# A decoder kernel on eight cores: TensorE's covered waits are left out by a table

## What was changed

Two things are done to TensorE's waits, and nothing to its matmuls, their order, or the banks. A table names, for a part and a semaphore (or for the bank's turn), the tiles or steps where the wait is left out, because the waits that stay cover it. In a few parts a wait is dropped by hand (`k_out` in the heads' `scores` and `values`, `q_out` in the wide `scores`) or moved, so that a load or the value's wait stands ahead of the other. The table takes out 107 waits. The waits of other engines stay.

```diff
+COVERED = {
+    ("prepare", "fourier", "four_loaded"): (2,),
+    ("prepare", "fourier", "turn"): (3,),
+    ("prepare", "heads", "turn"): (0, 1),
+    ("prepare", "heads_scales", "w_quant"): (0,),
+    ("prepare", "peaks", "turn"): (0,),
...
+    (ALIBI, "scores_0", "turn"): (2, 3),
+    (ALIBI, "scores_1", "turn"): (2, 3),
+    (ALIBI, "values", "h_q_out"): (0,),
+    (ALIBI, "weighed", "h_p_out"): (2,),
+    (ALIBI, "weighed", "h_v_out"): (0, 1, 3),
...
+    (WIDE, "scores", "wa_k_out"): (2,),
...
+    (CROSS, "scores", "h_q_out"): (3,),
...
+    (CROSS, "weighed", "h_v_out"): (0, 1, 2, 3),
...
+    (EXPERTS, "down", "ex_hl_out"): (2, 3),
+    (EXPERTS, "down", "sw_lo"): (0, 1, 4),
+    (EXPERTS, "down", "turn"): (0, 1, 2, 3),
+    (EXPERTS, "gate_up", "ex_hidden"): (4, 10),
+    (EXPERTS, "gate_up", "ex_xl_out"): (12, 24, 36),
+    (EXPERTS, "gate_up", "sw_lo"): (0, 2, 3, 5, 6, 7, 8, 9, 11),
+    (EXPERTS, "turned", "ex_hidden"): (1, 2, 3, 4, 7, 8, 11, 12, 14, 16, 17, 19),
+    (EXPERTS, "turned", "ex_hl_out"): (6, 9, 13, 18),
+    (EXPERTS, "turned", "turn"): (0, 1, 2, 3),
...
+def need(e, step, sem, value):
+
+    phase, part, number = step
+    if number not in COVERED.get((phase, part, sem.name), ()):
+        e.wait_ge(sem, value)
+
+
 def enter(k, eng, ph, role, u):
     users = TURNS[bank_of(ph, role, u)]
     turn = users.index((ph, role, u))
-    if turn > 0:
+    if turn > 0 and u not in COVERED.get((ph, role, "turn"), ()):
         before, its_role, tile = users[turn - 1]
         eng.wait_ge(*k.left[before, its_role](tile))
...
         if part == "scores":
             enter(k, e, ph, "scores_0", u)
             enter(k, e, ph, "scores_1", u)
-            e.wait_ge(s.q_out, base + u + 1)
-            e.wait_ge(s.k_out, base + u + 1)
+            need(e, (ph, part, t), s.q_out, base + u + 1)
...
         if part == "values":
-            e.wait_ge(s.k_out, base + u + 1)
-            e.wait_ge(s.q_out, base + u + 1)
-            if t == 0:
-                e.wait_ge(k.loaded["a0_vo"], 16)
+            if t == 0 and not cross:
+                need(e, (ph, part, t), k.loaded["a0_vo"], 16)
+            need(e, (ph, part, t), s.q_out, base + u + 1)
...
         if part == "weighed":
-            e.wait_ge(s.p_out, 2 * (base + u + 1))
-            e.wait_ge(s.v_out, base + u + 1)
+            need(e, (ph, part, t), s.v_out, base + u + 1)
+            need(e, (ph, part, t), s.p_out, 2 * (base + u + 1))
...
         if part == "scores":
-            e.wait_ge(s.q_out, u + 1)
-            e.wait_ge(s.k_out, u + 1)
-            e.wait_ge(s.ctx[u], 48)
+            need(e, (ph, part, u), s.ctx[u], 48)
+            need(e, (ph, part, u), s.k_out, u + 1)
...
             u, unit = divmod(i, NU)
             if u == 0:
-                e.wait_ge(k.w_lo_done, slices((unit + 1) * KC * 2 * FE))
+                need(e, (where, part, i), k.w_lo_done, slices((unit + 1) * KC * 2 * FE))
             if unit < 2:
                 enter(k, e, ph, ("units_0", "units_1")[unit], u)
             else:
-                e.wait_ge(s.hidden, i - 1)
+                need(e, (where, part, i), s.hidden, i - 1)
             if unit == 0:
-                e.wait_ge(s.xl_out, u + 1)
+                need(e, (where, part, i), s.xl_out, u + 1)
```

More of the change, by code:

```diff
@@ L339, in bank_of @@
     return next(bank for bank, users in enumerate(TURNS) if (ph, role, u) in users)
+COVERED = {
[4 more added lines that the diff above has]
+    ("prepare", "peaks", "turn"): (0,),
+    (ALIBI, "qk", "a0_small_loaded"): (0,),
+    (ALIBI, "qk", "filled"): (0,),
+    (ALIBI, "scores_0", "turn"): (2, 3),
[3 more added lines that the diff above has]
+    (ALIBI, "weighed", "h_v_out"): (0, 1, 3),
+    (WIDE, "keys", "turn"): (2,),
+    (WIDE, "qk", "wa_xt_out"): (0, 3),
+    (WIDE, "rows", "turn"): (2, 3),
+    (WIDE, "scores", "wa_k_out"): (2,),
+    (WIDE, "values", "wa_xt_out"): (0,),
+    (WIDE, "weighed", "wa_v_out"): (0, 1, 2, 3),
+    (FFN, "hidden", "turn"): (0, 1, 2, 3),
+    (FFN, "rows", "turn"): (0, 1, 2, 3),
+    (FOURIER, "coefs", "turn"): (0, 1, 2, 3),
+    (FOURIER, "turned", "late_loaded"): (0,),
+    (CROSS, "mixed", "turn"): (0, 1, 2, 3),
+    (CROSS, "scores", "h_q_out"): (3,),
+    (CROSS, "scores_0", "turn"): (0, 1, 2),
+    (CROSS, "scores_1", "turn"): (0, 1, 2, 3),
+    (CROSS, "weighed", "h_v_out"): (0, 1, 2, 3),
[8 more added lines that the diff above has]
+    (EXPERTS, "turned", "turn"): (0, 1, 2, 3),
+    (EXPERTS, "units_0", "turn"): (0,),
+    (EXPERTS, "units_1", "turn"): (0,),
+    (ROUTING, "logits", "ex_xl_out"): (0,),
+    (ROUTING, "rows", "turn"): (0, 1, 2, 3),
+}
+def need(e, step, sem, value):
+    phase, part, number = step
+    if number not in COVERED.get((phase, part, sem.name), ()):
+        e.wait_ge(sem, value)
 def enter(k, eng, ph, role, u):
@@ L547, in tensor @@
         if part == "fourier":
-            e.wait_ge(k.loaded["four"], 16)
+            need(e, ("prepare", part, i), k.loaded["four"], 16)
             enter(k, e, "prepare", "fourier", i)
@@ L564, in tensor @@
         if part == "heads_turned":
-            e.wait_ge(s_q, 4 * (i + 1))
+            need(e, ("prepare", part, i), s_q, 4 * (i + 1))
             enter(k, e, "prepare", "heads", i)
@@ L573, in tensor @@
         if part == "heads_scales":
-            e.wait_ge(s_q, 8)
+            need(e, ("prepare", part, i), s_q, 8)
             enter(k, e, "prepare", "scales", 0)
@@ L580, in tensor @@
         if part == "ffn_turned":
-            e.wait_ge(s_fam, 5)
+            need(e, ("prepare", part, i), s_fam, 5)
             enter(k, e, "prepare", "peaks", 0)
@@ L585, in tensor @@
         if part == "ffn_spread":
-            e.wait_ge(s_fws, 2)
+            need(e, ("prepare", part, i), s_fws, 2)
             e.matmul(peaks[:, P:P + 2], k.ones[0:2, :], peak_diag[0:2, :], start=True, stop=True).then_inc(s_gm, 1)
@@ L747, in tensor @@
         if part == "o_turned":
-            e.wait_ge(cs.o_out if cross else s.o_norm, u + 1)
+            need(e, (ph, part, t), cs.o_out if cross else s.o_norm, u + 1)
             for c in range(KC):
@@ L754, in tensor @@
             enter(k, e, ph, "mixed", u)
-            e.wait_ge(cs.rounded, u + 1)
+            need(e, (ph, part, t), cs.rounded, u + 1)
             for c in range(KC):
@@ L759, in tensor @@
         if part == "qk":
-            e.wait_ge(loaded[u], in_place)
+            need(e, (ph, part, t), loaded[u], in_place)
             if cross:
-                e.wait_ge(cs.dequant, u + 1)
+                need(e, (ph, part, t), cs.dequant, u + 1)
                 for c in range(KC):
@@ L768, in tensor @@
                 if t == 0:
-                    e.wait_ge(k.loaded["a0_qk"], 16)
+                    need(e, (ph, part, t), k.loaded["a0_qk"], 16)
             for dst, wt in ((low(u), None if cross else k.a0["wq"]), (high(u), wk)):
@@ L781, in tensor @@
             u, half = divmod(t, 2)
-            e.wait_ge(s.exped, 2 * (base + u) + half + 1)
+            need(e, (ph, part, t), s.exped, 2 * (base + u) + half + 1)
             for n in range(4):
@@ L787, in tensor @@
         if part == "o_projected":
-            e.wait_ge(s.ot_out, base + u + 1)
+            need(e, (ph, part, t), s.ot_out, base + u + 1)
             for c in range(KC):
@@ L794, in tensor @@
         if part == "x_projected":
-            e.wait_ge(cs.xt_out, u + 1)
+            need(e, (ph, part, t), cs.xt_out, u + 1)
             for c in range(KC):
@@ L1053, in tensor @@
             enter(k, e, ph, "keys", u)
-            e.wait_ge(s.xt_out, u + 1)
             if u == 0:
-                e.wait_ge(k.loaded["c0"], 16)
+                need(e, (ph, part, u), k.loaded["c0"], 16)
+            need(e, (ph, part, u), s.xt_out, u + 1)
             for at, n in ((0, "wq"), (D, "wk")):
@@ L1080, in tensor @@
         if part == "probs":
-            e.wait_ge(s.exped, u + 1)
+            need(e, (ph, part, u), s.exped, u + 1)
             e.transpose(keys_bank(u, P, 2 * P), pr[:], k.ident).then_inc(s.turned, 1)
         if part == "weighed":
-            e.wait_ge(s.pt_out, u + 1)
-            e.wait_ge(s.v_out, u + 1)
+            need(e, (ph, part, u), s.v_out, u + 1)
+            need(e, (ph, part, u), s.pt_out, u + 1)
             for c in range(KC):
@@ L1092, in tensor @@
         if part == "projected":
-            e.wait_ge(s.o_out, u + 1)
+            need(e, (ph, part, u), s.o_out, u + 1)
             for c in range(KC):
@@ L1268, in half_turned @@
         def half_turned(half):
-            e.wait_ge(s.h_rounded, u + 1)
+            need(e, (ph, part, u), s.h_rounded, u + 1)
             for n in range(NF // 2):
@@ L1275, in tensor @@
             enter(k, e, ph, "rows", u)
-            e.wait_ge(s.rounded, u + 1)
+            need(e, (ph, part, u), s.rounded, u + 1)
             for c in range(KC):
@@ L1292, in tensor @@
         if part == "projected":
-            e.wait_ge(s.ht_out, 2 * (u + 1))
```

(22 more changed lines are left out.)

## What the kernel has to compute

```python
x = _layernorm(x + _L0_attn_ref(x, ...))    # ALIBI: 16 heads of 16, biased by distance
x = _layernorm(x + _L0_xattn_ref(x, ...))   # WIDE: one head of 256 over a context and x itself
x = _layernorm(x + _L0_ffn_ref(x, ...))     # FFN: rows and weights rounded to 8 bits, gelu
x = _layernorm(x + _L1_attn_ref(x, ...))    # FOURIER: rows and running sums in a Fourier basis
x = _layernorm(x + _L1_xattn_ref(x, ...))   # CROSS: 16 heads, rounded projections, a mask
x = _layernorm(x + _L1_ffn_ref(x, ...))     # ROUTING and EXPERTS, below

def _L1_ffn_ref(x, Wr, Wg, Wu, Wd, Sg, Su, Sd, Wsg):
    probs = jax.nn.softmax(x @ Wr, axis=-1)
    routing_weights, selected = jax.lax.top_k(probs, 2)
    C = einsum('tk,tke->te', routing_weights, one_hot(selected, 8))
    expert_out = vmap(swiglu)(Wg, Wu, Wd)            # all 8 experts, 176 wide
    moe_out = einsum('te,eth->th', C, expert_out)
    return moe_out + sigmoid(x @ Wsg) * swiglu(x, Sg, Su, Sd)   # shared: 704 wide
```

## Baseline

| | |
|---|---|
| time, median of 3 runs | 222.28 us (221.17 to 223.27) |
| profiled execution, its own time | 223.19 us |
| span in its trace, slowest core | 220.9 us (all cores: 217.8 to 220.9) |
| TensorE matmuls busy | 197.4 us, 89% of the span, 1723 instructions |
| VectorE, ScalarE, GpSimd busy | 158.8, 133.7, 91.6 us |
| chain that ended last, TensorE's share | 68% |
| the chain's share of "issue" | 4% |

### Profiler output for the unedited kernel

How to read it: one execution, slowest core, us unless ns; L and a number is a source line. 1 busy time by engine, 2 the same in 40 slices (tenths; PEclk the granted TensorE clock), 3 DMA queues, 4 the chain that set the end, 5 groups by cost and what they waited for, 6 DMA issues and landing times.

```text
span 220.9 us, 4824 instructions; the slowest of 8 cores (217.8 to 220.9 us)
## 1 busy us (share of the span) xinstructions
PE 197.4 (89%) x1723; PEld 151.1 (68%) x1723; DVE 158.8 (72%) x479; ACT 133.7 (61%) x311; POOL 91.6 (41%) x132
## 2 busy tenths in 40 slices
PE   6497999999988796788979799999999999999990
PEld 6486887988866554465666657677777777677780
DVE  2029898997689889999989967889247665573632
ACT  2022958999878986485598969577971425323310
POOL 2015514934554772955555519557431140310101
PEclk9999999999999999999999969999999999999998
DMA  6999993140770411431111001303000000000000
GB/s 155 323 316 319 350 288 102 42 114 11 161 148 17 111 39 37 75 105 40 37 42 37 0 3 28 86 3 111 3 0 3 0 3 24 0 3 0 24 28 24
DMA packets 9815, 17.73 MB, mean 80 GB/s; under 512 B 1600, under 2 KB 8896, under 8 KB 9280
## 3 DMA queue, kind: packets, MB, share of 16 engines
q1 hardware_dynamic: 9792, 17.43, 27.9%
HBM read 16.90 MB, written 0.52 MB: 79 GB/s over the span
## 4 chain that ended last, share of the span: by engine, by line
PE 68%; DVE 11%; ACT 7%; DMA 5%; issue 4%; POOL 3%; SPq 1%; POOLq 0%; DVEq 0%; ACTq 0%
PE ps L1576 20%; PE ps L1601 10%; PE ps L775 6%; PE ps L743 4%; PE ps L1588 3%; PE ps L784 3%; PE ps L809 3%; DMA h_x_t<-in_x_t 3%; PE ps L818 2%; PE ps L1285 2%; DMA w_staged<-in_experts 2%; PE ps L1060 2%; DVE ff_scales L1247 2%; DVE h_k_masked L930 1%; PE ps L791 1%
## 5 line engine op out<-in xcount | busy, mean ns | idle before, releaser
L1576 PE MATMUL ps<-w_hi,shared 128*128 128x352 f16 x192 | 42.3, 316 | 0.0
L1610 ACT ACTIVATE ex_silu<-ps 128x176 f32<-128x176 f32 x48 | 15.2, 320 | 31.4 <-PE ps L1576 28.0
L642 POOL TENSOR_TENSOR w_lo<-w_staged,w_hi 128x400 f16<-128x400 f32 x32 | 30.2, 953 | 9.5 <-ACT w_staged L637 9.5
L1642 DVE SCALAR_TENSOR_TENSOR shared<-ex_silu,ex_coefs,ps 128x176 f32<-128x176 f32 x48 | 18.7, 391 | 13.0 <-ACT ex_silu L1610 12.8
L990 POOL TENSOR_TENSOR h_scores<-h_scores,h_row_max 128x512 f32<-128x512 f32 x16 | 16.6, 1045 | 21.9 <-DVE h_row_max L897 21.9
L1601 PE MATMUL ps<-w_hi,shared 128*128 128x256 f16 (+1 forms) x136 | 24.9, 273 | 0.0
L1576 PEld LDWEIGHTS ps<-w_hi,shared 128*128 128x128 f16 x192 | 18.0, 98 | 8.9 <-issue 1.4
L1576 PE MATMUL ps<-w_lo,shared 128*128 128x352 f16 x96 | 22.5, 316 | 0.0
L1654 DVE TENSOR_TENSOR shared<-ps,shared 128x512 f16<-128x512 f32 (+1 forms) x20 | 12.0, 602 | 10.2 <-ACT shared L1625 10.1
L1601 PE MATMUL ps<-w_lo,shared 128*128 128x256 f16 (+1 forms) x68 | 18.5, 272 | 0.0
L636 ACT ACTIVATE w_hi<-w_staged 128x400 f16<-128x400 f32 x32 | 17.1, 535 | 0.6 <-DMA w_staged<-in_experts 0.5
(11 more groups left out here) (236 smaller groups left out, 504.0 us busy)
## 6 DMA issues: line engine op xcount, KB each, us to landing
w_staged<-in_experts SPq DMA_DIRECT2D x32, 200.0 KB, 2.5
shared<-in_ffn SPq DMA_DIRECT2D x1, 2048.0 KB, 25.5
shared<-in_four SPq DMA_DIRECT2D x1, 1600.0 KB, 13.3
w_late<-in_late SPq DMA_DIRECT2D x1, 1483.0 KB, 17.2
w_c<-in_c SPq DMA_DIRECT2D x1, 1024.0 KB, 20.3
early<-in_a_qk SPq DMA_DIRECT2D x1, 512.0 KB, 4.9
h_x_t<-in_x_t SPq DMA_DIRECT2D x4, 128.0 KB, 12.1
early<-in_a_vo SPq DMA_DIRECT2D x1, 512.0 KB, 7.8
```

The costliest lines, as they stand in the source:

```text
L642: e.tensor_tensor(k.w_lo[:, cols], we[:, i % STAGED, :], k.w_hi[:, cols], ALU.subtract).then_inc(k.w_lo_done, 1)
L1576: m = e.matmul(unit_bank(i)[:, 0:2 * FE], xt[:, u % 2, a, n, :], gu[c][:, n, unit, :], start=(a + c + n == 0), stop=(a == 1 and n == KC - 1))
L1610: nc.scalar.activation(act[:, i % 2], unit_bank(i)[:, 0:FE], ACT.Silu, scale=LOGIT).then_inc(s.silu, 1)
L1642: e.scalar_tensor_tensor(out=h[:, u % 2, unit * FE:(unit + 1) * FE], in0=act[:, i % 2], scalar=co[:, u % 2, min(unit, E8):min(unit, E8) + ...
```

## Timing with the edit

Change in run time: -0.8%.

| | before | changed |
|---|---|---|
| median, 20 runs each | 223.22 us | 221.41 us |
| range | 221.12 to 224.76 | 220.47 to 224.38 |
| ratio, 95% interval | | 0.992 (0.990 to 0.995) |
| instructions on the profiled core | 4824 | 4710 |
| TensorE matmuls busy | 197.4 us, 89% | 195.1 us, 89% |

The kernel before now has 20 runs and a median of 223.22 us, where the first three had given 222.28 us. So the gain is 1.81 us, and by the interval of the ratio 1.1 to 2.3 us. One of the 20 runs of the changed kernel, and one of 23 later runs of the kernel before, fell into the chip's slower state and are left out of ratios and of counts by core.

What follows compares the result with a forecast made beforehand. Bounds: TensorE itself in the expert stage, and before that its short waits for other engines. 222.28 us less 0.9 us for six to ten starts gave 221.4 us, range 219.0 to 222.8 us.

Steps and rivals of the forecast that it cites:

- Nothing is gained in the expert stage: Expert stage, about 150 us to the end: matmuls run without a gap, met waits pass in their shadow; counted as nothing.
- A wait costs only where TensorE has run dry: At TensorE's starts: a wait can cost something only where TensorE has run dry and starts again.
- the 0.20 us between the two kinds of start: CROSS scores start 0.24 us after release, `weighed` 0.04 us; three waits that go could have cost the 0.20 us left.
- Six to ten starts at 0.05 to 0.2 us, 0.9 us in all: Starts with several waits on the path: six to ten estimated, 0.05 to 0.2 us each, about 0.9 us saved.
- The rival of 214.8 us: Each of the 107 waits costs 0.07 us on the path, giving 214.8 us; no separate chance given.
- The other, that changed start times bring new pauses before 150 us and a time of 223.5 us: Before 150 us: ScalarE and VectorE release TensorE later, two or three added starts of some 0.7 us; no separate chance.

## Looking back

### Why the time was forecast right, and steps of it were not

**The main cause.** The gain of 1.81 us (223.22 to 221.41 us) comes from three starts of TensorE in the CROSS stage, each of which had the wait that is met last on an instruction ahead of the weight load: some 0.43 us from the starts themselves, and about three quarters of the whole from the granted clock, which their longer pauses had let fall. With only the 16 waits of the CROSS scores and of the routing's first transposes left out, the kernel took 221.36 us. With only their order changed, and none left out, it took 221.09 us. With these put back in the changed kernel and all the others still left out, it took 223.48 us, and the kernel before beside it 223.14 us. With all waits of the kernel before in their place and only two extra matmuls in TensorE's longest pause, which keep the clock up, it took 221.81 us.

**"Nothing is gained in the expert stage": right.** 24 matmuls of `gate_up` took 3.58 us before and after. The wait instructions there, 51 ns each, pass in the shadow of the matmuls ahead of them. The forecast put more than half of the table's entries there; it is 45 of the 107 waits, and 50 with the routing's.

**"A wait costs only where TensorE has run dry": right in the main, but for another reason, and not only there.** The forecast gave the 0.20 us between the two kinds of start to the number of waits, three more in one than in the other. It is their order. A wait on an instruction of its own costs nothing while TensorE is still held by the wait on the weight load; if the one that comes last is on the instruction ahead, the next wait instruction and the weight load follow only then. With all four waits kept and the last to come placed on the weight load, the start followed its release by 0.04 us, not by 0.25 us. The start of `weighed` at 135.80 us, which had shown 0.04 us with two waits, is the same case: its last wait was on the weight load already. Nor had TensorE run dry at the scores of the second tile, in the kernel before, when the queries came: they ended at 116.13 us, the matmuls ahead at 116.33 us, and TensorE then stood idle for 0.15 us, because the second wait instruction is recorded only at 116.370 us and the weight load at 116.446 us. With the wait for the queries on the weight load this idle time is gone.

**"Six to ten starts at 0.05 to 0.2 us, 0.9 us in all": the step that was mis-sized.** Two count on the chain (tiles numbered from 0): 0.21 us at the scores of tile 2 (0.25 to 0.04 us after the queries), and 0.22 us at the scores of tile 1, which ended 1.24 us after the matmuls ahead of them and now end 1.02 us after them. The routing's transposes start 0.09 us sooner (idle time 0.24 to 0.15 us), but the scores behind them wait for ScalarE's queries, so this shortens a pause and not the chain. The sum is 0.43 us on these two cores' chains, half of what was forecast; on the cores whose third pause was 0.51 us it is 0.15 us more.

**What the forecast left out: the granted clock.** In the profiled execution of the kernel before it fell from 2.4 to 1.2 GHz on three of eight cores, at about 126 to 131 us, after pauses of 0.68, 0.24 and 0.36 us among TensorE's work. The page showed this as a 6 in the clock line; the forecast put it at nothing and did not ask what it cost. Core 7 took 1.51 us for the scores and 1.88 us for the next six matmuls, against 1.14 and 0.91 us at the full clock: 0.37 plus 0.97 us, 1.34 us. From the weighed values of the second tile to the end of the span the three cores with the fall took 96.3 us, the five without it 94.8 to 95.0 us, and the eight of the changed kernel 94.6 to 94.7 us. The metric is the slowest core, and in that execution the three cores with the fall were the three slowest. Over all runs 36 of 176 spans of single cores lay above 220 us before, and none of 48 where only the order of the waits at these starts was changed. With the waits shortened the pauses add up to 1.03 us instead of 1.28 us, and no core of the changed kernel's trace has the fall at this place. That this is the clock and not the waits is shown by the kernel before with all its waits and two extra matmuls of ones in the longest pause: 221.81 us against 223.14 us. The sum is then 0.43 plus 1.34, 1.77 us, against 1.81 us measured. That it comes so near is partly chance: the 1.34 us are one core's in one execution, and the gain is known to between 1.1 and 2.3 us. The Trainium skill, in TensorE: Matmul & The Clock Gate, "Part 1: The HAM clock gate", says that a gate sets TensorE's clock by how busy it has recently been, with 1.2 and 2.4 GHz as the two levels. The trace agrees in kind, with a granted clock of 0.67 on core 7 in 126 to 130 us.

**Why the level was right all the same.** The forecast took 0.9 us off 222.28 us. The kernel before was really at 223.22 us, 0.94 us higher, and the gain was twice the forecast, 0.91 us more; the two misses cancel in the time of 221.4 us, not in the gain. That they are of one size is luck.

**The rival of 214.8 us, 0.07 us for each of the 107 waits, is refuted:** 95 of them left out, with the others put back, gave a ratio of 1.001 (0.998 to 1.004). The other, that changed start times bring new pauses before 150 us and a time of 223.5 us, did not come about.

### What to carry to other kernels

Don't count waits; look at the starts where an engine has run dry, and put the wait that comes last on the instruction that does the work, with those already met ahead of it. In this program that means writing it first. A reorder at two places alone gave all that the whole table of 107 waits gave. Where the clock line of the page dips in the middle of a kernel, add up the pauses before the dip: a few tenths of a microsecond less of them, or extra matmuls in the longest, can be worth several times their own length on the slowest core.

### What was not expected of the hardware

- With three pauses of 1.26 to 1.44 us together the clock fell on 3 of 8 cores in one execution of the kernel before, and on 1 of 8 with the two places put back; with about 1.03 us it fell at this place on none of the 24 cores of three traces (the changed kernel, only 16 waits left out, only their order changed). The fall cost 1.34 us on its core. The length of the pauses does not decide it alone: cores 5 and 6 had a third pause of 0.51 or 0.52 us and no fall, cores 2 and 7 one of 0.35 or 0.36 us and the fall. As one fall on any of eight cores is enough, the slowest core meets one more often than a single core does. What else decides it on a core was not tried.
- The clock fell in two other stretches too, and no kernel here cures that. Near 10 us the fall stood on 2 of 8 cores both before and in the changed kernel; at 74 to 78 us it stood on cores 1 and 2 before, on none in the changed kernel, and on one core each in three of the four other traces. What these falls cost the slowest core was not tried.
- TensorE was busy for 3.62 of 4.00 us in the stretch in which the granted clock was 0.67, so a busy share near 90% doesn't show the loss; the mean time of a matmul does.
- Two wait instructions in a row behind a release don't always cost the same: in the kernel with the extra matmuls the chain of one core had 0.25 us of issue there and that of another 0.40 us. The kernel before has both as well: on core 7 the second wait instruction is recorded 0.11 us after the first, on core 3 0.27 us. What makes the 0.15 us between them was not tried.
